# Router scores of a tile from two matmuls instead of three, with VectorE adding the parts

### Which function is being tuned?

```python
scores = xt @ gate_w.T                       # xt: tokens x 128, gate_w: 8 x 128
_, idx = jax.lax.top_k(scores + biases, K)   # K = 2: which experts
topv, _ = jax.lax.top_k(scores, K)           # with what weight
p = jax.nn.sigmoid(topv)
p = p / jnp.sum(p, axis=-1, keepdims=True)
...
out = jnp.einsum('te,etd->td', comb, y) + shared
```

### Which lines change?

The gate's high and low halves lie side by side in memory, so one matmul of the token's high half by both gives 16 columns; the low half by the gate's high half is then added to the first 8 of them. A tile thus has 16 columns in PSUM, in two parts. VectorE copies the second part, adds the first to it, and adds the biases to the sum; each of the three waits for the one before it.

```diff
@@ read_scores, best_scores (VectorE)
                     dve.wait_ge(gate_psum, b + 1)
-                    nc.vector.tensor_copy(raw[:].rearrange("p j e -> p (j e)"), P_G[0:L, 0:TILES * E]).then_inc(route_step, 1)
-                    nc.vector.tensor_tensor(biased[:], P_G[0:L, 0:TILES * E].rearrange("p (j e) -> p j e", e=E),
+                    parts = P_G[0:L, 0:TILES * 2 * E].rearrange("p (j h e) -> p j h e", h=2, e=E)
+                    nc.vector.tensor_copy(biased[:], parts[:, :, 1, :]).then_inc(gate_saved, 1)
+                    dve.wait_ge(gate_saved, 2 * b + 1)
+                    nc.vector.tensor_tensor(raw[:], biased[:], parts[:, :, 0, :], ALU.add).then_inc(route_step, 1)
+                    dve.wait_ge(route_step, 4 * b + 1)
+                    nc.vector.tensor_tensor(biased[:], raw[:],
                                             bias_s[0:L, :].unsqueeze(1).to_broadcast([L, TILES, E]), ALU.add).then_inc(gate_saved, 1)
...
-                    dve.wait_ge(gate_saved, b + 1)
+                    dve.wait_ge(gate_saved, 2 * b + 2)
@@ keys, gate (TensorE)
-                            pe.wait_ge(gate_saved, b - 1)
+                            pe.wait_ge(gate_saved, 2 * b - 2)
...
-                        pe.wait_ge(gate_saved, b)
+                        pe.wait_ge(gate_saved, 2 * b)
                     for c in range(TILES):
-                        for n, (h, g) in enumerate(((0, 0), (0, 1), (1, 0))):
-                            last = nc.tensor.matmul(P_G[0:L, c * E:(c + 1) * E], xn2_t[:, c // HT, h, c % HT * L:(c % HT + 1) * L],
-                                                    gate_hl[:, g, :], start=(n == 0), stop=(n == 2))
+                        high_t, low_t = (xn2_t[:, c // HT, h, c % HT * L:(c % HT + 1) * L] for h in range(2))
+                        to = P_G[0:L, c * 2 * E:(c + 1) * 2 * E]
+                        nc.tensor.matmul(to, high_t, gate_hl[:].rearrange("p h e -> p (h e)"), start=True, stop=False)
+                        last = nc.tensor.matmul(to[:, 0:E], low_t, gate_hl[:, 0, :], start=False, stop=True)
                     last.then_inc(gate_psum, 1)
```

### What does the profiler show before the change?

How to read it: one execution, slowest core, us unless ns; L and a number is a source line. 1 busy time by engine, 2 the same in 40 slices (tenths; PEclk the granted TensorE clock), 3 DMA queues, 4 the chain that set the end, 5 groups by cost and what they waited for, 6 DMA issues and landing times.

```text
span 906.0 us, 22639 instructions
## 1 busy us (share of the span) xinstructions
PE 762.9 (84%) x6614; PEld 660.3 (73%) x6615; DVE 596.6 (66%) x2307; ACT 439.8 (49%) x711; POOL 597.4 (66%) x618
## 2 busy tenths in 40 slices
PE   4589899998999989989976608999999989989880
PEld 4477787777877777777764407999988978878780
DVE  5366778877788758977776473555545546666664
ACT  1455676556665557555643403544444434444330
POOL 2211477777777676777757773777777767767772
PEclk9799999999999999999998668999999989999995
DMA  7000111222111111411111133333333378898886
GB/s 270 23 23 23 49 31 56 59 62 60 32 55 58 56 43 45 101 36 39 34 31 42 47 92 90 104 102 105 106 103 106 106 180 207 219 239 221 216 196 155
DMA packets 104377, 86.55 MB, mean 96 GB/s; under 512 B 12790, under 2 KB 94116, under 8 KB 104055
## 3 DMA queue, kind: packets, MB, share of 16 engines
q1 hardware_dynamic: 81328, 47.53, 21.0%
q0 software_dynamic: 16192, 31.30, 11.6%
q10 hardware_dynamic: 6791, 6.98, 2.4%
HBM read 44.78 MB, written 42.32 MB: 96 GB/s over the span
## 4 chain that ended last, share of the span: by engine, by line
PE 39%; DVE 19%; issue 14%; ACT 9%; DMA 8%; POOL 7%; SPq 2%; DVEq 1%; POOLq 1%; ACTq 0%
PE bank L1325 7%; PE bank L1060 5%; PE bank L1061 4%; PE bank L1062 4%; ACT xn L602 3%; POOL results L502 3%; PE bank L1209 3%; DVE stats L730 3%; POOL routed L454 3%; PE bank L1185 3%; DMA x_in<-routed 2%; DMA results<-state,x_in 2%; PE bank L1303 2%; DVE split L837 2%; DVE top_idx L868 2%
## 5 line engine op out<-in xcount | busy, mean ns | idle before, releaser
L454 POOL DMA_INDIRECT routed<-rows,dst x256 | 271.0, 1058 | 115.9 <-issue 114.1
L502 POOL DMA_INDIRECT results<-state,x_in x190 | 190.2, 1001 | 79.3 <-issue 51.8
L673 ACT COPY q_t<-bank 128x512 f16<-128x512 f16 x125 | 73.1, 585 | 192.4 <-PE bank L1303 188.5
L1060 PE MATMUL bank<-q_t,w_h 128*128 128x256 f16 x500 | 138.6, 277 | 0.0
L1061 PE MATMUL bank<-q_t,w_h 128*128 128x256 f16 x500 | 138.1, 276 | 0.0
L1062 PE MATMUL bank<-q_t,w_l 128*128 128x256 f16 x500 | 138.1, 276 | 0.0
L1018 DVE TENSOR_TENSOR xn_t<-q_dec,bank 128x512 f32<-128x512 f32 x62 | 42.6, 687 | 64.7 <-ACT q_dec L680 59.1
L1018 DVE TENSOR_TENSOR q_dec<-q_t,bank 128x512 f32<-128x512 f32 x63 | 43.2, 686 | 59.0 <-ACT q_t L680 49.6
L1060 PE MATMUL bank<-xn_t,sw_h 128*128 128x480 f16 x128 | 49.0, 383 | 26.9 <-DVE hid L759 25.4
L502 POOL DMA_INDIRECT results<-state,ret_t x60 | 58.3, 972 | 20.0 <-issue 15.2
L1029 DVE TENSOR_SCALAR state<-bank,x_in 128x128 f32<-128x128 f32 x190 | 57.9, 346 | 19.4 <-PE bank L1325 8.7
(11 more groups left out here) (160 smaller groups left out, 1897.9 us busy)
## 6 DMA issues: line engine op xcount, KB each, us to landing
x_in<-routed SPq DMA_DIRECT2D x95, 132.0 KB
x_in<-x_t SPq DMA_DIRECT2D x16, 480.5 KB
xn<-results SPq DMA_DIRECT2D x15, 420.0 KB
xn_dec<-results SPq DMA_DIRECT2D x14, 420.0 KB
out<-resid SPq DMA_DIRECT2D x10, 420.0 KB
routed<-rows,dst POOLq DMA_INDIRECT x256
ret_t<-routed SPq DMA_DIRECT2D x30, 132.0 KB
results<-state,x_in POOLq DMA_INDIRECT x190
```

What stands on the lines that cost most here:

```text
L454: nc.gpsimd.indirect_dma_start(routed, bass.IndirectOffsetOnAxis(dst[v][:, n:n + 1], 0), rows[v][:, k, j, :], None, bounds_check=ROWS - 1, ...
L502: nc.gpsimd.indirect_dma_start(results, bass.IndirectOffsetOnAxis(xg[v][:, j, C:C + 1].bitcast(I32), 0), y_s[v % YS][:, j, :], None, bound ...
L673: nc.scalar.copy(xg_t[v % 2], P_T[v % 2][:].bitcast(F16)[:, 0:2 * R].rearrange("p (h r) -> p h r", h=2)).then_inc(xg_t_ready, 1)
L1060: nc.tensor.matmul(to, w_high, x[:, 0, :], start=True, stop=False)
```

### What were the times without the change?

| | |
|---|---|
| median of 3 runs | 910.1 us (907.15 to 910.51) |
| the profiled execution's own time | 907.86 us, its span 906.0 us |
| TensorE busy, weight loads beside it | 762.9 us (84%), 660.3 us (73%) |
| VectorE busy | 596.6 us (66%) |
| ScalarE busy | 439.8 us (49%) |
| GpSimd busy | 597.4 us (66%) |
| 256 scatters of GpSimd (L454) | 271.0 us busy, 115.9 us idle before them |
| stretch 131 to 189 us (58 us) | TensorE 53.53, VectorE 46.26, ScalarE 36.11, GpSimd 44.42 us busy |

### What happened to the run time?

Run time went up by 0.62%.

The changed kernel takes 915.81 us (median of 22 runs, 910.93 to 920.55) against 910.04 us (median of 22, 906.31 to 914.55): a ratio of 1.0062, with a 95% interval of 1.0046 to 1.0077. It is slower by 0.6%, and outside the range of the prediction. The profiled execution took 914.34 us, its span is 912.5 us, and TensorE's mean granted clock over it is 0.942; it was 0.946 before.

What follows compares the result with a forecast made beforehand. The prediction took the router link in the loop joining TensorE and VectorE as the bound: 0.48 us saved less 0.38 us added leaves 0.1 us a batch, 1.6 us over sixteen, partly swallowed by GpSimd; 909 us, range 903 to 914 us.

Steps and rivals of the forecast that it cites:

- Fewer router matmuls save 0.48 us a batch: TensorE's router: 24 matmuls take 1.45 us, paced by weight load; 16 would take about 0.97 us, 0.48 us less a batch.
- the way to a clear gain: If TensorE alone sets the step, the full 0.48 us a batch comes off: 902 us; faster by over 0.5%: 0.19.
- Three dependent operations cost VectorE 0.38 us more a batch: VectorE after the router: 0.27 us becomes some 0.65 us, with 0.04 us between dependent operations of 0.22 us.
- this leaves 0.1 us a batch: On the router link between TensorE and VectorE: 0.1 us gained a batch, 1.6 us over sixteen batches.
- the sum of TensorE's and VectorE's part of that link: In the pipeline step: each engine waits for the other, so TensorE's 0.48 us saving and VectorE's 0.38 us cost count together.
- GpSimd's scatters hold part of the steps: In the pipeline: scatters 1.3 us apart, some 16 a batch, set the pace of part of the steps and swallow some gain.
- The way to slower: VectorE's dependent gap several times as long on strided PSUM reads: about 914 us; slower by over 0.5%: 0.14.

Runs made afterwards that it cites:

- VectorE's half alone: Against the kernel before: still three router matmuls of 8 columns, but in two parts, which VectorE adds in three dependent operations; 923.8 us, ratio 1.0178.

### Why was the prediction wrong?

The prediction was 909 us, no change that matters, and the kernel became 0.6% slower, 915.81 against 910.04 us. The main cause is TensorE's clock. The three VectorE operations that now follow one another made TensorE wait 1.85 us in each step, instead of 1.43 us, for VectorE's product inside the shared expert (its hidden product). Behind that wait TensorE's granted clock now falls from 2.4 to 1.2 GHz in five of the fourteen pipeline steps from 75 to 481 us, four of which then last about 1.7 us longer (29.89 against 28.23 us). When two throwaway matmuls, some 0.4 us, stood in that wait and all else was the change, the kernel took 906.99 us against 910.07 us for the one before, ratio 0.9988 (0.9961 to 1.0014): no loss left. With six of them it was 909.15 against 909.51 us, and six in the kernel before gained nothing (909.31 us).

- *Fewer router matmuls save 0.48 us a batch, as 16 columns cost no more than 8.* Right: 1.01 us instead of 1.45 us, so 0.44 us. With this half of the change alone, VectorE reading only the first part of the columns, the kernel took 904.44 against 909.51 us. That is also near the 902 us which the prediction gave as the way to a clear gain; it needed VectorE's part left as it was.
- *Three dependent operations cost VectorE 0.38 us more a batch, by the 0.04 us between dependent ones.* Right: they start 0.26 us apart, and the next operation comes 0.66 to 0.74 us after the first where it came after 0.27 us.
- *On the link, the loop in which TensorE and VectorE wait for each other, this leaves 0.1 us a batch, and nothing else counts.* The first half held to within that 0.1 us: steps at the full clock last 28.23 us before and after, and the changed kernel with its wait filled by six matmuls takes as long as the one before. The second half is the step that failed: "So what counts is the sum of TensorE's and VectorE's part of that link, not TensorE's alone." For the length of a step the two parts do offset each other; for TensorE's wait they do not. Both engines go on from the end of the router, TensorE to its wait and VectorE to the hidden product that ends it. So the time saved in the router, ahead of that point, does not shorten the wait (1.44 us with TensorE's half of the change alone), while all of VectorE's added 0.4 us goes into it (1.92 us with VectorE's half alone). The clock behind the wait stood in no term of the sum; it was put at nothing without a reason, and it cost the 0.6%.
- *GpSimd's scatters hold part of the steps and swallow some of the gain.* Not tested by itself. With TensorE's half alone, 0.30 of the 0.44 us reached the steps of one kind (27.93 against 28.23 us).
- *The way to slower: a dependent gap several times as long, 914 us.* The time was near, the mechanism was not: the gap was as forecast.
- Fewer router matmuls as such do not lower the clock. The time at half clock (twice the missing share of the granted clock, times the span) is 93.0 us a run with TensorE's half alone, against 96.6 us in the kernel before and 114.5 us in the changed one. VectorE's half alone brought it to 117.1 us and the time to 923.8 us.

The Trainium skill, "TensorE: Matmul & The Clock Gate", section "What's actually happening", describes a gate with two clocks, 1.2 and 2.4 GHz, set by how busy the array has lately been. The trace agrees with the two levels: matmuls of 480 columns start 0.40 us apart behind the wait of 1.89 us in one step and 0.20 us apart in the next. The Trainium skill's section "HAM oscillation — how this bites in real kernels" on the same page tells of an array that goes cold in its waits for DMA. Here the lower clock came behind a wait for VectorE that was shorter than those, 1.79 to 1.89 us in four of the five steps.

Open: which steps are hit. The length of the wait alone does not decide it. In the changed kernel it is 1.76 to 1.90 us in thirteen of the fourteen steps, and the lower clock follows it in four of these; in the fourteenth it is 3.10 us and the clock falls, while a wait of 3.04 us at the same place in the kernel before was not followed by a fall. Also not tried was whether another way to add the parts, with VectorE's chain kept short, keeps the 5 us that TensorE's half alone gives.

### What carries over to other kernels?

Where two engines wait for each other in turn, as TensorE and VectorE do here, an exchange of time between them that leaves the loop's length alone can still cost, if it lengthens a wait of TensorE (here from 1.43 to 1.85 us): compare not only the length of the loop but TensorE's longest wait in it, before and after, and the start-to-start gap of the same matmul just behind that wait. Whether such a loss is the clock can be tested cheaply: fill the wait with matmuls that nobody reads, and do the same to the kernel before as a control. A change of two halves is worth running as two; here TensorE's half alone was 0.6% faster and VectorE's 1.8% slower.

### What did the runs show of the hardware that was not expected?

TensorE's clock fell in the midst of a stretch where the engine was busy for some 90% of the time (52.48 of 58 us from 131 to 189 us in the changed kernel), behind a wait of 1.9 us for VectorE's hidden product. Counted over the profiled executions without added matmuls and with two of them, thirteen steps of each: in 39 steps, of the kernel before, of TensorE's half alone and of the changed kernel with two added matmuls, this wait was 1.34 to 1.61 us, and no fall of the clock came behind it; in 26 steps, of the changed kernel and of VectorE's half alone, it was 1.75 to 2.10 us, and a fall came behind it in nine. The fourteenth step of each execution is left aside here; its wait was 2.71 to 3.10 us, and a fall came behind it in three of five. Two matmuls of 0.2 us in that wait changed the whole program by 0.7% of its time (ratio 1.0062 without them, 0.9988 with them).

Between small VectorE operations that depend on each other, the first two of which read 8 of every 16 columns in PSUM, no more than 0.04 us was seen (0.22 us long, 0.26 us apart).
